# Four convolution layers on one core: a table of measured order times replaced by times derived from the stage table, and a 2-element multiply moved from ScalarE to GpSimd

## The chip, the cores and the metric

The kernel runs on one core of one Trainium2 chip. The metric is the device time of one execution in microseconds (us).

## The reference, cut to what matters

Sixteen images `x` of 256 channels by 32x32 pixels go through four layers. Each adds its output to `x`, and each takes a group norm over 32 groups first.

```
x = x + L0(gn(x))   # 1x1 conv -> q; softmax(q q^T) q over the channels
x = x + L1(gn(x))   # t = relu(group_norm(1x1 conv)); 3x3 kernels made per pixel from t, times shifted values
x = x + L2(gn(x))   # depthwise 3x3, relu, prune by channel maximum, 1x1 conv, relu, prune
x = x + L3(gn(x))   # deformable conv: depthwise 3x3, layer norm, gelu -> 9 offsets and masks for 16 groups,
                    # bilinear sampling of the 1x1-projected image at those points, 1x1 conv
```

Everything is float32.

## The kernel before, in words

Every engine has one in-order instruction stream, written by three Python generators that are woven together. In pass `b` (from -1 to 16) the streams are:

- `side(b+1)`: all of layers 0 to 2 of image b+1, and layer 3 up to the offsets and masks.
- `taps(b)`: for image b, 18 *rows of weights* (units u = 0 to 17, two halves of nine) that hold the bilinear weights of the sampled neighbourhood, and the few sampled points that lie far away.
- `sample(b-1)`: for image b-1, in four quarters, the sampling as matmuls with those weights, the output projection and the final sum.

A generator yields a number, the *step* at which its next piece of work is to stand. `weave` always takes the stream whose next step is smallest; with equal steps the order is sample, taps, side. A step is no time: it only fixes each engine's order. An engine waits at its next instruction until the semaphores allow it, and all behind it waits too.

The stage table `STEP` is: gn0 -3, L0 3, L1 19, dyn 28, L2 39, pw 48, L3 52, ln 63, om 68, sparse 76, end 80. `side` takes its steps from it alone.

The pieces of a unit u, with the names used below:

- *build u* (VectorE, L1158 to L1186): up to three multiplies L1174 and two adds L1185 of 128x1344 elements into `spread`. A row with three taps near has five such instructions, with two taps three, with one tap one. Units 0 and 9 first multiply all of `hatx` by the mask (L1166). It waits until row u-2 has been kept. `BUILD_AT` gives two steps, one for the first three instructions, one for the rest.
- *sum u* (TensorE, L716 to L723): six matmuls with the identity into PSUM bank 1. It waits for build u and keep u-1.
- *keep u* (ScalarE, L1405 to L1419): two copies into a ring of two slots (L1414, L1417). It waits for sum u and until the stores of row u-2 have landed in DRAM.
- *store u* (the SP queue, L485 to L497): eight transfers to `taps_dram`, L496.

The pieces of a quarter: *band load* (SP queue, `load_band`, L429 to L442: eight transfers of 384 KB, L438, and four of 128 KB, L441; it waits until the quarter before has been sampled), *chunk load* (L511), *sample* parts 0 and 1 (TensorE, 64 matmuls each, L746), *evict* 0 and 1 (ScalarE, L1430), *one-hot* (VectorE, L1197), *project* (TensorE, 20 matmuls, L757 and L758), *result* (VectorE, two instructions, L1203) and *out store* (SP queue, L518).

The pieces of `side` that matter here: the group norm takes moments on VectorE (L838 to L845), a matmul (L534), five small VectorE instructions ending in the variance (L854), a power of -0.5 on GpSimd (L1450), on ScalarE two one-column multiplies for the shift (L1296) and two 128x1024 normalizing activations (L1300). In stage dyn, 36 products on TensorE (L606, two matmuls each) fill four PSUM banks in turn, and VectorE empties each with L904 and adds with L913. In stages L2 and L3 `replicate` (SP queue) issues 24 transfers of the normed image (L450), then follow depthwise matmuls (L674) and their evictions (L1349 in L2, L1369 in L3). In L2 the maximum over the evicted image (L923) decides on the pruned weights of the pointwise product. In L3 the normed image is copied (L1363) and projected (L629), the bias is added (L948), and after the depthwise matmuls the layer norm's mean (L538), square, variance and reciprocal (L959) follow. In stage om eight products L653 give the offsets and masks.

## Time and profile before

| | |
|---|---|
| runs | 5396.79 us median of 3 (5389.92 to 5414.26) |
| the profiled execution | 5396.79 us, span 5394.9 us |
| granted TensorE clock, mean | 0.848 of 2.4 GHz |
| VectorE busy | 3911.5 us, 73% |
| TensorE busy | 3745.0 us, 69% |
| ScalarE busy | 1698.0 us, 31% |
| hardware DMA queue | 652.48 MB, 46.7% of the 16 engines' span |

The span is the time from the first to the last instruction that the profiler recorded on the core; the device time has 1.89 us more around it. Busy shares are means over the whole span.

### The profile page before, as it was taken

How to read it: one execution, taken by the hardware profiler on the slowest of the kernel's cores; microseconds unless marked ns; L12 is line 12 of the kernel's file. 1: busy time of each engine (PE TensorE's matmuls, PEld its weight loads, DVE VectorE, ACT ScalarE, POOL GpSimd, SP SyncE). 2: the span in 40 equal slices, each digit the busy share in tenths (PEclk: the TensorE clock that was granted, in tenths of full speed). 3: DMA queues.
4: the chain of work that ended last, by engine and by line, in shares of the span. 5: the costliest groups of instructions: out<-in, count | busy, mean ns of one | idle time of the engine just before them, and what ended most of it. 6: DMA issues, size and time to landing. Idle time of an engine off the chain costs nothing.

```text
span 5394.9 us, 53362 instructions
## 1 busy us (share of the span) xinstructions
PE 3745.0 (69%) x19572; PEld 2021.7 (37%) x19572; DVE 3911.5 (73%) x5203; ACT 1698.0 (31%) x2273; POOL 372.0 (7%) x229
## 2 busy tenths in 40 slices
PE   5466576777767677776767777676777767677543
PEld 2232334434343343434334343434434343433332
DVE  5377786868778686877868688786868878686642
ACT  1242333324233332423333242333324233322310
POOL 0010100001010000101000010100001000000001
PEclk9778798988979898897989889798988979798676
DMA  9324345354534536453453645345364544536463
GB/s 421 90 54 87 91 111 147 71 148 117 143 99 108 147 73 151 117 140 102 108 146 72 153 117 139 102 105 141 73 159 117 130 112 96 138 85 151 117 151 89
DMA packets 656870, 663.35 MB, mean 123 GB/s; under 512 B 476064, under 2 KB 557984, under 8 KB 652640
## 3 DMA queue, kind: packets, MB, share of 16 engines
q1 hardware_dynamic: 652624, 652.48, 46.7%
q0 software_dynamic: 3984, 7.45, 0.5%
q8 instruction: 155, 2.54, 0.2%
q14 instruction: 107, 0.88, 0.0%
HBM read 280.10 MB, written 275.78 MB: 103 GB/s over the span
## 4 chain that ended last, share of the span: by engine, by line
DVE 38%; PE 20%; SPq 19%; ACT 10%; issue 7%; DMA 4%; POOL 2%; DVEq 0%; POOLq 0%; ACTq 0%
SPq L450 8%; SPq L496 6%; DVE spread L1185 5%; DVE work L913 5%; DVE partial L1174 5%; DVE work L904 4%; PE ps L653 4%; PE ps L538 4%; SPq L438 4%; DVE spread L1174 3%; DMA near<-img_dram 3%; PE ps L606 2%; POOL small L1450 2%; PE ps L721 2%; DVE work L959 2%
## 5 line engine op out<-in xcount | busy, mean ns | idle before, releaser
L1414 ACT ACTIVATE partial<-spread 128x128 f32<-128x128 f32 x288 | 125.2, 435 | 1715.8 <-PE ps L723 1423.6
L606 PE MATMUL ps<-work,w2x 128*128 128x512 f32 x1152 | 550.0, 611 | 140.6 <-DVE work L904 129.5
L721 PE MATMUL ps<-spread,cst 128*128 128x448 f32 x576 | 342.8, 682 | 382.1 <-DVE spread L1185 281.8
L1185 DVE TENSOR_TENSOR spread<-spread,partial 128x1344 f32<-128x1344 f32 x384 | 598.3, 1558 | 13.2
L1174 DVE TENSOR_TENSOR partial<-haty,hatx 128x1344 f32<-128x1344 f32 x384 | 596.7, 1554 | 5.5
L1174 DVE TENSOR_TENSOR spread<-haty,hatx 128x1344 f32<-128x1344 f32 x288 | 445.4, 1556 | 157.0 <-ACT partial L1417 70.3
L904 DVE SCALAR_TENSOR_TENSOR work<-ps,cols,qx 128x512 f32<-128x512 f32 x576 | 405.3, 746 | 15.2 <-PE ps L606 5.5
L746 PE MATMUL ps<-band,near 128*16 128x96 f32 (+1 forms) x8192 | 260.8, 288 | 190.0 <-DMA near<-img_dram 142.3
L606 PEld LDWEIGHTS ps<-work,w2x 128*128 128x128 f32 x1152 | 200.9, 188 | 489.6 <-DVE work L904 373.9
L1450 POOL TENSOR_TENSOR small<-small,cst 128x2 f32<-128x2 f32 (+1 forms) x80 | 193.5, 2418 | 2702.3 <-DVE small L854 2702.3
L653 PE MATMUL ps<-wts,work 128*128 128x432 f32 x512 | 229.7, 616 | 185.4 <-ACT work L1384 185.4
L757 PE MATMUL ps<-samp,wout 128*128 128x256 f32 x1024 | 302.5, 448 | 78.8 <-ACT samp L1430 78.8
L538 PE MATMUL ps<-xp,wts 128*128 128x512 f32 x640 | 308.3, 626 | 34.5 <-ACT xp L1300 17.9
L746 PEld LDWEIGHTS ps<-band,near 128*16 128x16 f32 x8192 | 222.9, 107 | 259.2 <-issue 189.5
L913 DVE TENSOR_TENSOR work<-work 128x1024 f32<-128x1024 f32 x256 | 313.6, 1225 | 8.7
L721 PEld LDWEIGHTS ps<-spread,cst 128*128 128x128 f32 x576 | 105.0, 216 | 522.4 <-DVE spread L1185 351.2
L1417 ACT ACTIVATE partial<-ps 128x448 f32<-128x448 f32 x288 | 292.8, 1017 | 0.0
L722 PE MATMUL ps<-spread,cst 128*128 128x384 f32 x576 | 288.6, 589 | 0.0
L723 PE MATMUL ps<-spread,cst 128*128 128x384 f32 x576 | 278.1, 569 | 0.0
L757 PEld LDWEIGHTS ps<-samp,wout 128*128 128x128 f32 x1024 | 230.4, 230 | 126.5 <-ACT samp L1430 83.5
L674 PE MATMUL ps<-qx,wdw 96*32 96x512 f32 (+1 forms) x768 | 210.5, 708 | 69.7 <-DMA mout<-xp 69.7
L538 PE MATMUL ps<-qx,work 128*128 128x512 f32 x512 | 232.4, 608 | 16.7 <-DVE work L928 16.0
(242 smaller groups left out, 5877.8 us busy)
## 6 DMA issues: line engine op xcount, KB each, us to landing
band<-taps_dram SPq DMA_DIRECT2D x512, 384.0 KB
taps_dram<-partial SPq DMA_DIRECT2D x1280, 48.0 KB
work<-xp SPq DMA_DIRECT2D x384, 132.0 KB, 2.6
near<-img_dram SPq DMA_DIRECT2D x256, 128.0 KB
qx<-xp SPq DMA_DIRECT2D x192, 132.0 KB, 2.7
img_dram<-band SPq DMA_DIRECT2D x6, 4096.0 KB, 42.8
taps_dram<-band SPq DMA_DIRECT2D x6, 4096.0 KB, 87.4
om_now<-om SPq DMA_DIRECT2D x32, 576.0 KB, 4.8
```

The source lines that it names most:

```text
L450: sp.dma_start(copies(k, j)[dx * QUAD:(dx + 1) * QUAD, :], xp[j * QUAD:(j + 1) * QUAD, k, dx:dx + SHIFT]).then_inc(s_rep[k], 16)
L496: sp.dma_start(cells, ring[b * XP + first:b * XP + last, r, :].rearrange("p (r c) -> p r c", r=REACHED))\
L538: mm = pe.matmul(bank(b), w(k), t(k), start=(k == 0), stop=(k == K - 1))
L606: pe.matmul(bank(4 + i % 4), w2x[:, half, tap, :], tr[:, h * HALF:(h + 1) * HALF], start=True, stop=True).then_inc(s_w, 1)
L653: mm = pe.matmul(bank(4 + t % 4, OM), acc[:, k, t * P:(t + 1) * P], wt("om_w", k), start=(k == 0), stop=(k == K - 1))
L721: pe.matmul(bank(1, inner), ident, parts[:, 1, :], start=True, stop=False)
L746: mm = pe.matmul(o, near[:, j, g * CG:(g + 1) * CG], band[:, :, j, a:z, g, :], start=(c == 0 and j == 0), stop=(j == JB - 1), skip_group_c ...
L757: pe.matmul(o, wout[:, gq, half * P:(half + 1) * P], samp[:, gq, :], start=(gq == 0), stop=False)
L904: vec.scalar_tensor_tensor(out=t.rearrange("p (h w) -> p h w", w=W), in0=bank(4 + i % 4).rearrange("p (h w) -> p h w", w=W), scalar=col("b ...
L913: vec.tensor_tensor(o, o, work[:, 3 * N:4 * N], ALU.add).then_inc(s_v, 1)
L1174: return build(vec.tensor_tensor(o, haty[:, :, 3 * i:3 * i + 3, :].rearrange("p e j a -> p j e a"), cells, ALU.mult))
L1185: done = build(vec.tensor_tensor(total, total, spare, ALU.add))
```

## The change: what it does

It has two parts.

**Order.** The written-out step lists are replaced by lists computed from `STEP`. Both halves of a build stand together. Keep u stands 0.2 steps behind sum u, and store u 0.4 behind. One-hot, chunk load, the later band loads and the out store follow from the steps of sample, evict and result. The first band load of image n moves from pass n+1 (`sample`, step 1.924) to pass n (`taps`, step om + 6 = 74). Worked out, the new steps are:

```
          before                                       after
build     2.404 2.539 4.283 6.571 9.805 11.42          -0.7 4 5 7 9 11
 (first)  15.972 24.763 28.628                         14 23.5 28.2
          41.103 41.133 41.521 42.026 48.331           42.5 43 43.5 44 49
          55.051 56.792 58.065 60.236                  55.5 58 59 65
sum       0.145 4.19 6.403 9.391 11.763 12.304         0.9 5.6 6.6 8.6 10.6 12.6
          19.694 26.758 37.656                         15.6 25.1 29.8
          42.274 42.947 44.644 46.663 50.762           43.6 43.8 44.5 45.5 50.6
          56.309 57.411 60.424 63.061                  57.1 59 60.2 66.6
sample    12.675/18.357 37.446/38.233                  20.1/25.5 41/42
          51.121/53.373 71.692/75.936                  54/55 73/74
evict     14.677/16.014 38.61/39.32                    22.5/27.3 42.1/43.5
          52.705/56.707 68.405/74.49                   55.1/57.2 73.6/76
project   22.833 40.269 56.694 73.895                  29.5 44.5 57.6 76.5
result    23.35 47.45 58.26 80.338                     31.1 48 62 80
band load 1.924 20.961 43.046 56.015                   74 (a pass earlier) 27.8 44.0 57.7
hats 1    35.165                                       29
```

**Shift.** In the group norms of `x` the product of negative mean and reciprocal deviation, two one-column `Copy` activations on ScalarE and a semaphore of its own, becomes one 128x2 multiply on GpSimd behind the power. ScalarE then waits for that multiply alone.

```diff
+BUILD_AT = [STEP["gn0"] + 2.3] + [STEP["L0"] + i for i in (1, 2, 4, 6, 8, 11)] + [STEP["L1"] + 4.5, STEP["dyn"] + 0.2] \
+    + [STEP["L2"] + 3.5, STEP["L2"] + 4, STEP["L2"] + 4.5, STEP["L2"] + 5, STEP["pw"] + 1, STEP["L3"] + 3.5, STEP["L3"] + 6,
+       STEP["L3"] + 7, STEP["ln"] + 2]
+SUM_AT = [at + 1.6 for at in BUILD_AT[:9]] + [STEP["L2"] + 4.6, STEP["L2"] + 4.8, STEP["L2"] + 5.5, STEP["L2"] + 6.5, STEP["pw"] + 2.6,
+    STEP["L3"] + 5.1, STEP["L3"] + 7, STEP["L3"] + 8.2, STEP["ln"] + 3.6]
...
+SAMPLE_AT = [STEP["L1"] + 1.1, STEP["L2"] + 2, STEP["L3"] + 2, STEP["om"] + 5]
+SECOND_AT = [STEP["L1"] + 6.5, STEP["L2"] + 3, STEP["L3"] + 3, STEP["om"] + 6]
...
@@ sync, taps
-                    yield STORE_AT[u]
+                    yield SUM_AT[u] + 0.4
...
+                yield FIRST_BAND_AT
                 for r in range(RING):
                     sp.wait_ge(s_w2[r], 16 * YB * ROWS_A_SLOT * (n + 1))
                 slot, uses = slot_of(n)
                 sp.wait_ge(s_imgw[slot], uses * 16 * TILES)
                 load_band(n, 0)
@@ sync, sample
-                    yield CHUNK_AT[quarter]
+                    at = SAMPLE_AT[quarter]
+                    yield at - 1
...
+                    yield EVICT_AT[quarter][1] + 0.5
                     if quarter < 3:
-                        yield BAND_AT[quarter + 1]
                         load_band(n, quarter + 1)
-                    yield STORED_AT[quarter]
+                    yield RESULT_AT[quarter] + 0.5
@@ vector, rows_of_weights
-                    yield BUILD_AT[u][0]
+                    yield BUILD_AT[u]
...
-                    for step, i in enumerate(TAPS_NEAR[u][1:]):
-                        if step:
-                            yield BUILD_AT[u][1]
+                    for i in TAPS_NEAR[u][1:]:
@@ vector, sample
-                    yield ONEHOT_AT[quarter]
+                    yield SAMPLE_AT[quarter] + 0.5
@@ scalar, group_norm
-                    ac.wait_ge(s_rstd, f * 5 + (1, 2, 4, 5)[i])
-                    for k in HALVES:
-                        act.activation(small[:, 54 + k:55 + k], small[:, 52 + k:53 + k], ACT.Copy, scale=small[:, 28 + k:29 + k])\
-                            .then_inc(s_shift, 1)
-                    ac.wait_ge(s_shift, f * 8 + 2 * i + 2)
+                    ac.wait_ge(s_rstd, f * 9 + (2, 4, 7, 9)[i])
@@ scalar, rows_of_weights
-                    yield KEEP_AT[u]
+                    yield SUM_AT[u] + 0.2
@@ gpsimd, rstd
+                    done = f * 9 + {1: 0, 2: 2, 3: 4, 4: 5, 5: 7}[stat]
                     po.wait_ge(s_var, f * 5 + stat)
                     pool.tensor_tensor(small[:, 28:28 + c], small[:, 24:24 + c], cst_("half")[:, 0:c], ALU.pow)\
                         .then_inc(s_rstd, 1)
+                    if stat != 3:
+                        po.wait_ge(s_rstd, done + 1)
+                        pool.tensor_tensor(small[:, 54:54 + c], small[:, 52:52 + c], small[:, 28:28 + c], ALU.mult)\
+                            .then_inc(s_rstd, 1)
```

## Rows read from the trace of the kernel before

**Rows 1.** The profile's page: busy shares, and the chain that ended last by engine.

```profile
PE 3745.0 (69%) x19572; PEld 2021.7 (37%) x19572; DVE 3911.5 (73%) x5203; ACT 1698.0 (31%) x2273; POOL 372.0 (7%) x229
...
DVE 38%; PE 20%; SPq 19%; ACT 10%; issue 7%; DMA 4%; POOL 2%; DVEq 0%; POOLq 0%; ACTq 0%
```

**Rows 2.** The chain in order of time: start us, us, what.

```profile
1180.51 14.51 PE ps L653 x32
...
4976.87 14.14 PE ps L653 x32
```

**Rows 3.** VectorE's timeline in one pass: start, us, instruction [idle before, releaser].

```profile
2793.57 0.87 DVE L1203 SCALAR_TENSOR_TENSOR res<-ps,cols,res 128x256 f32<-128x256 f32 x2
...
2801.86 4.35 DVE L1166 TENSOR_TENSOR hatx<-hatx,om 128x4032 f32<-128x4032 f32 x1
2807.08 3.03 DVE L1174 TENSOR_TENSOR spread<-haty,hatx 128x1344 f32<-128x1344 f32 x2 [0.87 <-DVE hatx L1166]
...
2814.53 1.56 DVE L1174 TENSOR_TENSOR spread<-haty,hatx 128x1344 f32<-128x1344 f32 x1 [1.37 <-ACT partial L1417]
...
2858.92 0.42 DVE L1107 COPY work<-ps 128x256 f32<-128x256 f32 x1 [2.77 <-PE ps L695]
...
2864.32 0.42 DVE L1156 COPY mixed<-ps 128x256 f32<-128x256 f32 x1 [2.67 <-PE ps L702]
...
3010.53 0.16 DVE L849 COPY small<-ps 128x4 f32<-128x4 f32 x1 [2.78 <-PE ps L534]
...
3063.47 6.55 DVE L959 RECIPROCAL work<-work 128x1024 f32<-128x1024 f32 x1 [7.83 <-ACT work L1378]
```

**Rows 4.** ScalarE's timeline in the same pass.

```profile
2789.22 1.16 ACT L1397 ACTIVATE qx<-keys 128x1152 f32<-128x1152 f32 x1 [7.57 <-DVE om L996]
...
2960.18 0.48 ACT L1296 ACTIVATE small<-small 128x1 f32<-128x1 f32 x2 [9.05 <-POOL small L1450]
...
2988.06 0.78 ACT L1349 ACTIVATE qx<-ps,cols 128x512 f32<-128x512 f32 x1 [1.74 <-PE ps L674]
...
3009.05 0.44 ACT L1414 ACTIVATE partial<-spread 128x128 f32<-128x128 f32 x1 [10.04 <-DMA taps_dram<-partial]
```

**Rows 5.** TensorE's timeline in the same pass.

```profile
2781.70 3.78 PE L757 MATMUL ps<-samp,wout 128*128 128x256 f32 x8 [5.34 <-ACT samp L1430]
...
2864.12 7.12 PE L538 MATMUL ps<-qx,work 128*128 128x512 f32 x16
...
2900.53 8.85 PE L606 MATMUL ps<-work,w2x 128*128 128x512 f32 x20 [0.69 <-ACT qx L1331]
```

**Rows 6.** The page's costliest groups: out<-in xcount, busy us, mean ns, idle before.

```profile
L721 PE MATMUL ps<-spread,cst 128*128 128x448 f32 x576 | 342.8, 682 | 382.1 <-DVE spread L1185 281.8
L904 DVE SCALAR_TENSOR_TENSOR work<-ps,cols,qx 128x512 f32<-128x512 f32 x576 | 405.3, 746 | 15.2 <-PE ps L606 5.5
L746 PE MATMUL ps<-band,near 128*16 128x96 f32 (+1 forms) x8192 | 260.8, 288 | 190.0 <-DMA near<-img_dram 142.3
L757 PE MATMUL ps<-samp,wout 128*128 128x256 f32 x1024 | 302.5, 448 | 78.8 <-ACT samp L1430 78.8
L913 DVE TENSOR_TENSOR work<-work 128x1024 f32<-128x1024 f32 x256 | 313.6, 1225 | 8.7
```

**Rows 7.** GpSimd's timeline in the same pass.

```profile
2802.03 4.73 POOL L1450 TENSOR_TENSOR small<-small,cst 128x2 f32<-128x2 f32 x1 [41.84 <-DVE small L854]
...
2880.64 0.72 POOL L1450 TENSOR_TENSOR small<-small,cst 128x2 f32<-128x2 f32 x1 [6.06 <-DVE small L854]
...
3011.43 1.93 POOL L1450 TENSOR_TENSOR small<-small,cst 128x2 f32<-128x2 f32 x1 [51.29 <-DVE small L854]
```

**Rows 8.** The SP queue's timeline in the same pass: issuing time of the transfers.

```profile
2978.43 8.61 SPq L496 DMA_DIRECT2D taps_dram<-partial  x16
2987.08 6.46 SPq L438 DMA_DIRECT2D band<-taps_dram  x8
2993.59 2.48 SPq L441 DMA_DIRECT2D near<-img_dram  x4
```

More of the change, by code:

```diff
@@ L76 @@
 TAPS_NEAR = [[i for i in range(3) if abs(u % D - R - (i - 1)) <= REACH] for u in range(UNITS)]
 BUILT = list(accumulate(2 * len(near) - 1 + (u % D == 0) for u, near in enumerate(TAPS_NEAR)))
-BUILD_AT = [(2.404, 2.529), (2.539, 3.184), (4.283, 5.047), (6.571, 7.31), (9.805, 11.41), (11.42, 11.43), (15.972, 18.559), (24.763, 28.485), (28.628, 28.731), (41.103, 41.123), (41.133, 41.143), (41.521, 41.899), (42.026, 42.68), (48.331, 48.714), (55.051, 55.061), (56.792, 56.895), (58.065, 58.085), (60.236, 62.112)]
@@ L80 @@
-SUM_AT = [0.145, 4.19, 6.403, 9.391, 11.763, 12.304, 19.694, 26.758, 37.656, 42.274, 42.947, 44.644, 46.663, 50.762, 56.309, 57.411, 60.424, 63.061]
-KEEP_AT = [2.481, 4.802, 5.901, 8.632, 10.817, 10.827, 18.717, 30.583, 37.959, 42.951, 43.188, 44.623, 48.429, 51.241, 57.005, 57.371, 61.201, 64.074]
-STORE_AT = [-6.09, 2.96, 4.646, 7.139, 8.951, 8.961, 19.557, 29.796, 39.505, 42.743, 42.98, 43.981, 46.644, 52.671, 57.39, 57.756, 61.09, 61.1]
-SECOND_HATS_AT = 35.165
-SAMPLE_AT = [(12.675, 18.357), (37.446, 38.233), (51.121, 53.373), (71.692, 75.936)]
@@ L85 @@
-ONEHOT_AT = [17.937, 34.544, 55.466, 64.717]
-CHUNK_AT = [8.974, 33.795, 48.536, 62.162]
-EVICT_AT = [(14.677, 16.014), (38.61, 39.32), (52.705, 56.707), (68.405, 74.49)]
-BAND_AT = [1.924, 20.961, 43.046, 56.015]
-PROJECT_AT = [22.833, 40.269, 56.694, 73.895]
-RESULT_AT = [23.35, 47.45, 58.26, 80.338]
-STORED_AT = [19.551, 39.583, 59.997, 69.883]
+SECOND_HATS_AT = STEP["dyn"] + 1
+FIRST_BAND_AT = STEP["om"] + 6
+SAMPLE_AT = [STEP["L1"] + 1.1, STEP["L2"] + 2, STEP["L3"] + 2, STEP["om"] + 5]
+SECOND_AT = [STEP["L1"] + 6.5, STEP["L2"] + 3, STEP["L3"] + 3, STEP["om"] + 6]
@@ L93 @@
+EVICT_AT = [(STEP["L1"] + 3.5, STEP["L1"] + 8.3), (STEP["L2"] + 3.1, STEP["L2"] + 4.5), (STEP["L3"] + 3.1, STEP["L3"] + 5.2),
+            (STEP["om"] + 5.6, STEP["om"] + 8)]
+PROJECT_AT = [STEP["dyn"] + 1.5, STEP["L2"] + 5.5, STEP["L3"] + 5.6, STEP["om"] + 8.5]
+RESULT_AT = [STEP["dyn"] + 3.1, STEP["pw"], STEP["ln"] - 1, STEP["end"]]
 POINTERS_AT, PLACES_AT, VALUES_AT, TURNED_AT, MIXED_AT = (STEP["L0"] + i for i in (1.5, 4.5, 8.5, 9.5, 11.5))
@@ L246, in build @@
         s_rstd = sem("s_group_rstd")
-        s_shift = sem("s_group_shift")
         s_norm = sem("s_normed")
@@ L497, in taps @@
                             .then_inc(s_w2[r], 16)
-            def sample(n):
-                yield BAND_AT[0]
+                yield FIRST_BAND_AT
                 for r in range(RING):
@@ L505, in sample @@
                 load_band(n, 0)
+            def sample(n):
+                slot, uses = slot_of(n)
                 for quarter in range(4):
-                    yield CHUNK_AT[quarter]
+                    at = SAMPLE_AT[quarter]
+                    yield at - 1
                     k = 4 * n + quarter
@@ L731, in sample @@
                     for part in range(2):
-                        yield SAMPLE_AT[quarter][part]
+                        yield (SAMPLE_AT, SECOND_AT)[part][quarter]
                         wait(pe, s_samp, 2 * at + part)
@@ L886, in side @@
                 yield STEP["L1"] + 8
-                ve.wait_ge(s_rstd, f * 5 + 3)
+                ve.wait_ge(s_rstd, f * 9 + 5)
                 link(vec.tensor_tensor(small[:, 40:41], col("t_gamma"), small[:, 28:29], ALU.mult))
```

## The prediction

> **What bounds the kernel now.** I read the page first. VectorE is busy 73% of the span, TensorE 69%, and the chain that ended last is shared by VectorE (38%), TensorE (20%), the SP queue (19%) and ScalarE (10%) [rows 1]. No engine is full, so what counts is who waits for whom, stage by stage. The chain in order of time gives the beat: the product of stage om comes back after (4976.87 - 1180.51) / 12 = 316.4 us [rows 2]. I then read one pass (2792 to 3110 us) on each engine's timeline and laid the new step numbers over it. A pass has a dense VectorE part (gn0 to the end of dyn) in which the builds fill every gap but a few: 1.37, 2.77 and 2.67 us are the larger ones [rows 3]. Behind it comes a part in which two replicates, two band loads, nine rows of stores and the image go through the one SP queue nearly back to back; [rows 8] show its middle. There the order of SP, ScalarE and TensorE sets the time, and VectorE waits, 7.83 us before the reciprocal for example [rows 3].
>
> **The change, part by part.** I count the delay per full pass. There are 14 passes with all three streams (b = 1 to 14).
>
> (a) *Last quarter.* Evict 1 moves behind the sign activation, which starts at 2789.22 and takes 1.16 us plus 0.2 for its sum [rows 4]; evict and project 3 follow it at about 2791. The project of this place began at 2781.70 and its first eight of 20 matmuls took 3.78 us [rows 5]; the mean of a project is 302.5/64 = 4.7 us and a little [rows 6], the one here some 7. It ends at 2798. VectorE is through with `take` at 2793.5 (result 3 ran there at once [rows 3]), and result 3 stands ahead of the next gn0, so VectorE waits 4.5 us where it had no wait. Of that it wins back about half of the 0.87 us that build 0 waited for the hats [rows 3], which come 0.6 later. **+4.0.**
>
> (b) *Attention.* Builds 1 to 5 keep their places. Pointers before build 2 hides the 1.37, and `turn` before sum 5 and mixed after build 6 remove the 2.77 and the 2.67 [rows 3]: -6.8, and the one-hot leaves (-0.35). But sum 6 now stands ahead of the attention product and waits for all of build 6 (five instructions of 1.56 us [rows 3]). Behind build 6 VectorE waits for sum 6 (342.8/288 x 1216/448 columns = 3.2 us on average [rows 6], 3.9 after an idle), then for the first quarter of the 7.12 us of products [rows 5], 1.8, then (1.8 - 0.75) three times: 8.9. **+1.8.**
>
> (c) *Group norm of L1.* There the power met an idle VectorE and took 0.72 us; at gn0 and gn3 it took 4.73 and 1.93 [rows 7]. At gn0 it ended at 2806.76, 0.55 us after L1166 beside it (2801.86 + 4.35 = 2806.21 [rows 3]): it stretches to the end of the large VectorE instruction that runs beside it. Build 7 now follows the variance at once. So the power takes 1.93, the multiply behind it meets the next instruction of 1.56 and ends at 3.7, against 0.72 + 0.48 for ScalarE's pair [rows 4]. **+2.4**, on the path to t.
> The Trainium skill (SBUF — State Buffer, Who interferes with whom) has a VectorE instruction with two SBUF inputs and a GpSimd one that reads SBUF exclude each other for a whole instruction. By that rule every moved multiply may pay one more VectorE instruction, 1.56 us a norm less the 0.5 of the pair.
>
> (d) *t.* Sum 7 and keep 7 now stand ahead of the relu on ScalarE. 3.2 for the sum [rows 6], 0.44 [rows 4] and about 1 for the keep's two copies, 2.2 of it beside work that was there. **+2.4.**
>
> (e) *dyn.* Project 0 (4.7) and sum 8 (3.2) move between the second and the third group of four products. 20 matmuls took 8.85 us [rows 5], so 16 are done at 7.1, and the next product comes after 7.1 + 4.7 + 3.2 = 15.0. VectorE has build 8 (1.56), eight L904 (405.3/576 = 0.70 each) and three L913 (1.22) [rows 6] to do: with the first wait, work to 11.2. It waits 3.8, and result 0 (0.87) now lies in the dense part, a one-hot (0.35, an estimate: 256 elements at the pace of L904's 512) leaves it. **+4.3.**
>
> (f) *gn2.* One-hot 1 comes between variance and L1166, which at gn2 stands beside the power as it does at gn0. The power (4.73 there [rows 7]) may slip through before it and the multiply take its place; or both pay. Bounds -0.2 and +1.6; I take **+0.5**, nearer to the first, since the one-hot has a single SBUF input.
>
> (g) *From replicate L2 to the reciprocal.* The largest. Before: replicate to 2978.43, stores 9 and 10, band load 2 from 2987.08 to 2996.07 [rows 8]. Now band load 2 comes ahead of store 9 (both at step 44.0, sample wins), thus from 2978.4 to 2987.4. Keep 11 stands ahead of the second eviction of h and needs store 9 landed. What a store behind a band load costs is in the trace: keep 13 waited 10.04 us until 3009.05 for the stores issued just behind the load that ended at 2996.07 [rows 4, 8], 13 us after its end. So store 9 lands at 2987.4 + 13 = 3000.4, keep 11 takes 1.4, and the two evictions end at 3003.3, against 2988.06 + 0.78 = 2988.84 [rows 4]: **+14.5**. Were the band load no obstacle and the landing free, store 9 would be through at 2987.4 + 4.3 (half of 8.61 [rows 8]), the evictions at 2994.7; then +5.8. I take the 13 us row, as it is the same transfers in the same order. Queued behind keep 11 are h, behind it L923, the pruned weights, the product, h2 and the group norm of L3. Project 1 (4.7) also moves in between the depthwise matmuls, but it ends sooner and hides under this wait. Behind it: gn3's matmul is ahead of sample 2, so the 2.78 us wait [rows 3] shrinks to under 1 (-1.9). The projection L629 comes behind evict 0 (0.5) and sample part 1 (260.8/128 = 2.0 [rows 6]): +2.5. From there TensorE does the same work as before in another order up to the mean, but sum 17 leaves the path between mean and variance (2.2 of its 3.2, as the square stays). **Together +12.9.**
>
> *Costed at nothing.* Steps of chunk loads and out stores: SP waits in front of them, most of all in dyn, where it has one row to store. The second hats at 29: ScalarE ran them in dyn already, they wait for build 8. The band load of the next image at step 74 (12 transfers, 8.9 us [rows 8]): SP waits there for the keys anyway; the om tables land behind it, and pointers stand after build 1. It leaves the stretch of stores in L0, where no wait for a store was on the path. Keep 17 behind store 15 and band load 3: under the 6.55 us reciprocal [rows 3]; without that cover up to 5 us. Renumbered semaphores: no time. The shift on GpSimd at gn0 hides behind sum 0, at gn3 the one-hot lets the power through, equal.
>
> *Sum.* 4.0 + 1.8 + 2.4 + 2.4 + 4.3 + 0.5 + 12.9 = 28.3 us a pass, 14 times 396. Pass 0 has (b), (c), (d): +6. The last image's first band load starts before its out store: -3. The profiled execution took 5396.79 us, which is also the median: 5396.8 + 399 = **5796 us**.
>
> A rule on the other side of (g): by the Trainium skill (DMA: Bandwidth & Descriptors, Two DMAs through the same engine are not ordered) descriptors of one queue start in order but are pipelined. The trace agrees with the first half: the store behind the load waited 13 us.
>
> **The rivals.**
> - *A store does not queue behind a band load.* Against it stands the 10.04 us wait [rows 4]. For it: here the load starts while the replicate's data is mostly through, so it may drain sooner. (g) falls by 14.5 - 5.8 = 8.7, all by 122: 5674 us.
> - *Later stages absorb half.* Gaps that I add may be one gap: if VectorE is late by (a) to (e), SP reaches gn2 with nothing queued, and sample and band parts find TensorE idle. 14 us a pass: 5595 us. Against it: the waits follow each other through in-order queues and each was worked out with the others in.
> - *The lock takes its full price.* Each moved multiply and power pays 1.56 more in gn2 and gn3, 3.1 a pass: 5840 us. For it: the 1.93 and 4.73 [rows 7]. It is the rule named under (c).
> - *Nothing moves.* Builds fill the new gaps, as VectorE has 3911.5/16 = 244 us of work in a beat of 316 [rows 1, 2]: 5397 us. Only possible if TensorE and ScalarE reorder freely, which they don't.
> - *Faster.* One mechanism: removing the three gaps of (b), 6.8 us a pass. It decides only if attention is not held by sum 6, that is, if build 6 ends before the exponentials do; and if (g) is hidden. 14 x 6.8 = 95: 5302 us. It turns as soon as the other terms exceed 6.8, and (a) and (e) alone are 8.3.
>
> **How the numbers follow.** Forecast 0.57, no queueing 0.18, half absorbed 0.10, lock 0.08, nothing 0.03, faster 0.04. The range goes from 5620 (no queueing, and (b) and (d) at half) to 5890 (all high bounds and 2 us a pass for TensorE at its lower clock after longer idles). Half a per cent, 27 us, is about what a measurement tells from no change; slower by more than that has 0.93.
>
> **What would show it.** The beat of om rises to 344 to 345 us. Result 3 waits some 4.5 us for L758, VectorE waits near 4 us inside dyn for L606, keep 11 waits over 10 us for `taps_dram` ahead of the second L1349, and L923's second wait grows by 12 to 15. The two GpSimd instructions of L1's norm take near 4 us together. Wrong if the beat grows by less than 15, or if stores behind band load 2 land within 2 us.

## The result and the profile after

| | before | after |
|---|---|---|
| median | 5402.69 us of 4 (5389.92 to 5414.26) | 5747.83 us of 4 (5739.59 to 5752.39) |
| profiled execution | 5396.79 us, span 5394.9 | 5757.05 us, span 5755.2 |
| granted TensorE clock, mean | 0.848 | 0.821 |

The ratio is 1.0637, with a 95% interval of 1.0608 to 1.0668: the change makes the kernel slower by 6.4%, 345 us. The prediction was 5796 us with a range of 5620 to 5890.

The page of the changed kernel, first its busy shares and then the chain that ended last by engine:

```profile
PE 3724.8 (65%) x19572; PEld 2036.4 (35%) x19572; DVE 3914.6 (68%) x5203; ACT 1659.7 (29%) x2145; POOL 410.3 (7%) x293
...
DVE 38%; PE 32%; ACT 10%; SPq 9%; issue 6%; POOL 3%; DMA 3%; DVEq 0%; ACTq 0%; POOLq 0%
```

Against [rows 1] the engines do the same work: VectorE 3914.6 us for 3911.5, TensorE 3724.8 for 3745.0. What grew is the time in which they wait. In the chain TensorE rises from 20% to 32% and the SP queue falls from 19% to 9%. The chain in order of time has the beat:

```profile
1239.53 13.80 PE ps L652 x32
...
5355.70 13.95 PE ps L652 x32
```

(5355.70 - 1239.53) / 12 = 343.0 us, against 316.4 [rows 2]: +26.6 a pass. The whole 360.3 us between the two spans is, from one product of om to the next: -3.7 up to the first (240.06 against 243.72), +10.0 in pass 0, +372.4 in the 14 full passes, and -18.5 behind the last one, which started 399.5 us before the end instead of 418.0. The full passes of the changed kernel are not alike: most take 340.7 to 342.1 us or 344.0 to 345.0. The one read below takes 344.8 us, one of the long ones.

VectorE's timeline in the pass that answers to [rows 3]: start, us, instruction, and in brackets the idle time before it and what ended it.

```profile
2992.71 0.88 DVE L1200 SCALAR_TENSOR_TENSOR res<-ps,cols,res 128x256 f32<-128x256 f32 x2 [5.01 <-PE ps L757]
...
3053.66 0.42 DVE L1106 COPY work<-ps 128x256 f32<-128x256 f32 x1 [0.53 <-PE ps L694]
...
3070.95 0.75 DVE L875 SCALAR_TENSOR_TENSOR x<-ps,small,x 128x512 f32<-128x512 f32 x1 [6.33 <-PE ps L537]
...
3120.60 1.61 DVE L903 SCALAR_TENSOR_TENSOR work<-ps,cols,qx 128x512 f32<-128x512 f32 x2 [3.30 <-PE ps L605]
...
3211.35 1.22 DVE L922 TENSOR_REDUCE small<-qx 128x1 f32<-128x1024 f32 x1 [15.23 <-ACT qx L1342]
...
3232.29 0.16 DVE L848 COPY small<-ps 128x4 f32<-128x4 f32 x1 [0.68 <-PE ps L533]
...
3286.05 6.55 DVE L958 RECIPROCAL work<-work 128x1024 f32<-128x1024 f32 x1 [5.83 <-ACT work L1371]
```

Result 3, which had no wait, now has 5.01 us. The 2.77 us ahead of `work` are 0.53. The first group of dyn behind project 0 has 3.30. The maximum over the second half of h waits 15.23. The 2.78 us at gn3 are 0.68.

ScalarE and TensorE in the same pass:

```profile
3208.90 0.42 ACT L1407 ACTIVATE partial<-spread 128x128 f32<-128x128 f32 x1 [19.83 <-DMA taps_dram<-partial]
...
3209.91 1.40 ACT L1342 ACTIVATE qx<-ps,cols 128x512 f32<-128x512 f32 x2
```

```profile
2985.06 3.78 PE L756 MATMUL ps<-samp,wout 128*128 128x256 f32 x8 [14.62 <-ACT samp L1423]
...
3086.94 8.66 PE L537 MATMUL ps<-xp,wts 128*128 128x512 f32 x16 [3.38 <-ACT xp L1293]
...
3210.25 1.83 PE L720 MATMUL ps<-spread,cst 128*128 128x448 f32 x2 [10.96 <-ACT partial L1410]
...
3214.44 7.98 PE L537 MATMUL ps<-qx,work 128*128 128x512 f32 x16
```

Project 3 starts at 2985.06, behind the sign activation, as (a) had it. Keep 11 waits 19.83 us for the stores of row 9, and the second half of h is evicted behind it. On TensorE the same keep holds sum 12 for 10.96 us, and the pointwise products stand behind sum 12: two queues are held by one landing.

The SP queue and the windows of that wait show why it is so long. First the issuing times of the transfers, then stretches of the same time: start and end, us, busy time and instructions of each engine, granted clock, mean busy share of the 16 DMA engines, GB/s. The engines stand in the order TensorE, TensorE's weight loads, VectorE, ScalarE, GpSimd.

```profile
3179.77 7.68 SPq L447 DMA_DIRECT2D work<-xp  x12
3187.50 6.46 SPq L435 DMA_DIRECT2D band<-taps_dram  x8
3194.00 2.48 SPq L438 DMA_DIRECT2D near<-img_dram  x4
3196.53 23.20 SPq L493 DMA_DIRECT2D taps_dram<-partial  x32
```

```profile
3196.00:3200.00 4.00, 3.30 (x32) 0.78 (x24) 0.12 (x1) 0.00 (x0) 0.00 (x0) 1.00 0.93 239
3200.00:3204.00 4.00, 0.00 (x0) 0.00 (x0) 0.00 (x0) 0.00 (x0) 0.00 (x0) 0.83 0.79 252
3204.00:3209.00 5.00, 0.00 (x0) 0.00 (x0) 0.00 (x0) 0.10 (x1) 0.00 (x0) 0.50 0.84 181
```

The band load is issued when the last piece of the replicate is (3187.5), ahead of store 9; store 9 is issued at 3196.5 and keep 11 begins 12.4 us after that. TensorE finishes its depthwise products at the start of this time (the 3.30 us of the first window), and then no compute engine works until keep 11; the DMA engines are busy 79 to 93% at 181 to 252 GB/s. The load is 8 x 384 + 4 x 128 KB = 3.6 MB; as an estimate, at some 230 GB/s it takes about 16 us from 3187.5, so most of the wait is transfer time. When the load's own data had landed the trace does not show. Without the load ahead keep 11 begins 6.9 us after store 9 is issued (2776.65 to 2783.52, in band2_back below). So the load costs twice: the store is issued 9.0 us later, and it takes 12.4 us to land instead of 6.9.

GpSimd in the same pass, the power (L1444) and the multiply (L1448) of each norm:

```profile
3001.18 4.73 POOL L1444 TENSOR_TENSOR small<-small,cst 128x2 f32<-128x2 f32 x1 [46.94 <-DVE small L853]
3005.99 1.02 POOL L1448 TENSOR_TENSOR small<-small 128x2 f32<-128x2 f32 x1
...
3081.59 1.96 POOL L1444 TENSOR_TENSOR small<-small,cst 128x2 f32<-128x2 f32 x1 [2.72 <-DVE small L853]
3083.62 0.85 POOL L1448 TENSOR_TENSOR small<-small 128x2 f32<-128x2 f32 x1
...
3165.01 0.73 POOL L1444 TENSOR_TENSOR small<-small,cst 128x2 f32<-128x2 f32 x1 [66.88 <-DVE small L853]
3165.83 3.68 POOL L1448 TENSOR_TENSOR small<-small 128x2 f32<-128x2 f32 x1
```

### The passes cut at six points

The clearest reading of all kernels is the pass cut into stretches: from the reciprocal to the first normalizing activation of gn0, from there to that of the group norm of L1 (gn1), to the relu of t, to the norm of L2 (gn2), to that of L3 (gn3), and back to the reciprocal. Means over ten to twelve full passes, in us, worked out from the starts in each kernel's ScalarE and VectorE timelines:

| kernel | recip-gn0 | gn0-gn1 | gn1-relu | relu-gn2 | gn2-gn3 | gn3-recip | pass |
|---|---|---|---|---|---|---|---|
| before | 60.44 | 74.61 | 14.70 | 64.02 | 52.07 | 50.22 | 316.1 |
| after | 65.48 | 77.42 | 17.68 | 67.32 | 64.19 | 50.86 | 343.0 |
| shift_only | 59.97 | 74.54 | 14.71 | 64.53 | 52.95 | 49.70 | 316.4 |
| band2_back | 65.65 | 77.46 | 17.69 | 67.33 | 52.02 | 50.95 | 331.1 |
| project1_back | 65.33 | 77.40 | 17.67 | 67.32 | 63.26 | 50.59 | 341.6 |
| band2_project1_back | 64.92 | 77.34 | 17.64 | 67.32 | 51.08 | 50.02 | 328.3 |
| band2_early_in_before | 60.21 | 74.47 | 14.71 | 64.05 | 64.38 | 47.36 | 325.2 |
| evict3_back | 59.66 | 79.39 | 17.86 | 67.32 | 64.01 | 50.69 | 338.9 |
| project0_back | 65.42 | 77.41 | 17.68 | 63.98 | 63.82 | 50.64 | 339.0 |
| sum6_back | 65.41 | 68.49 | 18.72 | 67.32 | 63.46 | 50.52 | 333.9 |
| keep7_back | 65.49 | 75.53 | 14.71 | 77.35 | 63.12 | 50.65 | 346.8 |
| keep11_behind_h | 65.48 | 77.42 | 17.69 | 67.32 | 64.20 | 50.62 | 342.7 |
| keep11_sum12_back | 65.25 | 77.38 | 17.66 | 67.32 | 59.47 | 50.84 | 337.9 |
| all_back | 59.44 | 67.64 | 15.94 | 64.13 | 52.08 | 50.41 | 309.6 |

The 26.9 us of the change are 5.0 + 2.8 + 3.0 + 3.3 + 12.1 + 0.6. One mark needs care: in the changed kernel gn0's normalizing activation starts 1.65 us behind VectorE's first build (3007.04 against 3005.39), in the kernel before only 0.3 (2807.39 against 2807.08). So of the 5.0 us in recip-gn0 the first build sees 3.8, and the rest comes out of gn0-gn1 again. Each kernel below is read from its row.

### The profile page after: what moved, and what is told of

The parts are those of the page before. It is cut to its first block, busy times and chain, and to the rows that moved or that the text cites. A ratio compares the mean times of both kernels' runs of the same rounds, so it can differ in the third digit from the quotient of the medians.

```text
span 5755.2 us, 53298 instructions
## 1 busy us (share of the span) xinstructions
PE 3724.8 (65%) x19572; PEld 2036.4 (35%) x19572; DVE 3914.6 (68%) x5203; ACT 1659.7 (29%) x2145; POOL 410.3 (7%) x293
## 4 chain that ended last, share of the span: by engine, by line
DVE 38%; PE 32%; ACT 10%; SPq 9%; issue 6%; POOL 3%; DMA 3%; DVEq 0%; ACTq 0%; POOLq 0%
PE ps L537 10%; DVE spread L1182 5%; DVE partial L1173 5%; SPq L447 4%; DVE work L912 4%; PE ps L652 4%; DVE work L903 3%; DVE spread L1173 3%; PE ps L673 3%; PE ps L605 3%; PE ps L628 2%; SPq L493 2%; SPq L435 2%; DVE stats L837 2%; PE ps L720 2%
## 5 line engine op out<-in xcount | busy, mean ns | idle before, releaser
L1293 ACT ACTIVATE xp<-x,small 128x1024 f32<-128x1024 f32 x128 | 151.9, 1234 | 1159.6 <-POOL small L1448 1159.6
L745 PE MATMUL ps<-band,near 128*16 128x96 f32 (+1 forms) x8192 | 328.6, 336 | 224.5 <-ACT samp L1423 139.8
L756 PE MATMUL ps<-samp,wout 128*128 128x256 f32 x1024 | 280.0, 422 | 209.3 <-ACT samp L1423 209.3
L537 PE MATMUL ps<-xp,wts 128*128 128x512 f32 x640 | 322.0, 650 | 84.4 <-ACT xp L1293 62.0
L745 PEld LDWEIGHTS ps<-band,near 128*16 128x16 f32 x8192 | 266.8, 125 | 289.3 <-ACT samp L1423 155.4
L1444 POOL TENSOR_TENSOR small<-small,cst 128x2 f32<-128x2 f32 (+1 forms) x80 | 139.0, 1738 | 2976.0 <-DVE small L853 2976.0
L533 PE MATMUL ps<-small,cst 128*128 128x4 f32 (+1 forms) x160 | 41.2, 328 | 438.2 <-DVE small L844 427.2
L756 PEld LDWEIGHTS ps<-samp,wout 128*128 128x128 f32 x1024 | 216.1, 214 | 268.5 <-ACT samp L1423 213.8
```

The source lines that it names most:

```text
L537: mm = pe.matmul(bank(b), w(k), t(k), start=(k == 0), stop=(k == K - 1))
L745: mm = pe.matmul(o, near[:, j, g * CG:(g + 1) * CG], band[:, :, j, a:z, g, :], start=(c == 0 and j == 0), stop=(j == JB - 1), skip_group_c ...
L756: pe.matmul(o, wout[:, gq, half * P:(half + 1) * P], samp[:, gq, :], start=(gq == 0), stop=False)
```

## The experiments

Times are medians; ratios are to the kernel before on the same chip, with 95% intervals.

**shift_only: the multiply alone.** The kernel before with all its orders, and only the power's follow-up moved from ScalarE to GpSimd.

```diff
-                    ac.wait_ge(s_rstd, f * 5 + (1, 2, 4, 5)[i])
-                    for k in HALVES:
-                        act.activation(small[:, 54 + k:55 + k], small[:, 52 + k:53 + k], ACT.Copy, scale=small[:, 28 + k:29 + k])\
...
+                    if stat != 3:
+                        po.wait_ge(s_rstd, done + 1)
+                        pool.tensor_tensor(small[:, 54:54 + c], small[:, 52:52 + c], small[:, 28:28 + c], ALU.mult)\
```

> The kernel before with only the shift moved to GpSimd, its order as it was. My theory: the moved multiply costs in the norms what its second instruction adds behind the power, less ScalarE's 0.5 us pair, and only where a VectorE instruction stands beside it: 0 to 1 us a norm, of which gn0 hides. So 0 to 30 us slower in all, 5400 to 5430 us, and the change's 345 us are the order's. Rival (the lock takes its full price, each norm pays 1.6 us more, four norms, 15 images): 5490 us or more.

Measured: 5398.2 us, ratio 0.9996 (0.9981 to 1.0011). The shift by itself costs nothing. The time lies just under the expected 5400 to 5430. The rival with the full price of the lock is out for this order of the work; what the change pays in L1 comes from the build that its order sets beside the pair (keep7_back, below).

**band2_back: band load 2 behind store 9 again.** The changed kernel, with one step of one transfer group put back:

```diff
-                    yield EVICT_AT[quarter][1] + 0.5
+                    yield EVICT_AT[quarter][1] + (0.8 if quarter == 1 else 0.5)
```

> The changed kernel with one queue position undone: band load 2 again behind stores 9 and 10 on the SP queue (step 44.3 for 44.0). My theory (store 9 lands only when the band load ahead of it has been drained, keep 11 waits for it, h and the pruned weights behind keep 11): keep 11 no longer waits about 20 us, the second eviction of h follows the depthwise matmuls at once, some 11 us sooner in each of 14 passes: about 5595 us. Rival (TensorE's order sets that time, project 1 between the depthwise matmuls): at most 2 us a pass, 5720 us or more.

Measured: 5590.68 us, ratio 1.0350 (1.0323 to 1.0377), so 157 us of the 345. The stretch gn2-gn3 goes from 64.19 to 52.02, to what it was before (52.07). The issue of stores 9 and 10 on this kernel's SP queue, and ScalarE's timeline in that stretch:

```profile
2776.65 9.19 SPq L493 DMA_DIRECT2D taps_dram<-partial  x16
...
2783.52 0.46 ACT L1407 ACTIVATE partial<-spread 128x128 f32<-128x128 f32 x1 [5.64 <-DMA taps_dram<-partial]
...
2785.64 0.78 ACT L1342 ACTIVATE qx<-ps,cols 128x512 f32<-128x512 f32 x1 [0.80 <-PE ps L673]
2788.17 0.78 ACT L1342 ACTIVATE qx<-ps,cols 128x512 f32<-128x512 f32 x1 [1.75 <-PE ps L673]
```

Keep 11 still stands ahead of the second half of h, but it waits 5.64 us instead of 19.83, and the eviction behind it now waits for its own matmuls. The position of the keep is harmless as long as the landing is early.

**project1_back: project 1 behind the second eviction of h.**

```diff
-PROJECT_AT = [STEP["dyn"] + 1.5, STEP["L2"] + 5.5,
+PROJECT_AT = [STEP["dyn"] + 1.5, STEP["L2"] + 6.2,
```

> The changed kernel with project 1 behind the second depthwise product instead of ahead of it (step 45.2 for 44.5). My theory: hidden, as keep 11 waits for the transfer anyway: 5748 us, within 10. Rival (TensorE's order is what delays h): 4.7 us a pass sooner, 5682 us.

Measured: 5750.95 us, ratio 1.0654 (1.0626 to 1.0682): nothing, as expected. Project 1 is hidden under keep 11's wait.

**band2_project1_back: both.**

> Both positions undone at once: band load 2 behind stores 9 and 10, and project 1 behind the second depthwise product. With the wait of keep 11 gone (beat 331.1 us, 5591 us), project 1 is no longer hidden: my theory says 4.6 us a pass sooner than with the band load alone, 5525 us, although the same move alone gave nothing (5751 us). Rival (the SP queue's own work is what bounds this stretch then): 5580 to 5600 us.

Measured: 5550.42 us, ratio 1.0282 (1.0260 to 1.0303), 40 us less than band2_back. With the cover gone, project 1's place costs 2.8 us a pass (331.1 to 328.3), some in gn2-gn3 and in the two stretches behind. That is less than the 4.7 us of the project's matmuls; neither expectation was met, the number lies between them. "Costs nothing" was true of the changed kernel only.

**band2_early_in_before: the suspected cost put into the kernel before.**

```diff
-BAND_AT = [1.924, 20.961, 43.046, 56.015]
-STORED_AT = [19.551, 39.583, 59.997, 69.883]
+BAND_AT = [1.924, 20.961, 42.74, 56.015]
+STORED_AT = [19.551, 43.1, 59.997, 69.883]
```

> The converse on the kernel before: only band load 2 moved ahead of stores 9 and 10 (its out store follows as before). My theory: the second eviction of h comes 13 us later and 11 to 13 us of that stay in the beat: 14 times, 5550 to 5585 us. Rival (the delay needs the other changes too, the slack of the old order takes it in): 5400 to 5450 us.

Measured: 5511.46 us, ratio 1.0202 (1.0175 to 1.0228). The wait appears in full; ScalarE's timeline of this kernel:

```profile
3061.98 0.43 ACT L1414 ACTIVATE partial<-spread 128x128 f32<-128x128 f32 x1 [17.34 <-DMA taps_dram<-partial]
```

gn2-gn3 grows from 52.07 to 64.38, as in the changed kernel (64.19). But gn3-recip shrinks from 50.22 to 47.36, so 9.1 us a pass remain of 12.3. The order before has 2.9 us of slack behind gn3 that the delay uses; in the changed kernel this slack is not there, and the same delay is paid in full. The expectation had the mechanism, and its lower end was 39 us too high.

**evict3_back: eviction 1 and project 3 of the last quarter ahead of the keys.**

```diff
-            (STEP["om"] + 5.6, STEP["om"] + 8)]
+            (STEP["om"] + 5.6, STEP["om"] + 6.5)]
-PROJECT_AT = [..., STEP["L3"] + 5.6, STEP["om"] + 8.5]
+PROJECT_AT = [..., STEP["L3"] + 5.6, STEP["om"] + 6.6]
```

> The changed kernel with evict 1 of the last quarter ahead of the sign activation again (om + 6.5 for om + 8) and project 3 behind it (om + 6.6). My theory (step a): result 3 waits for nothing, the next gn0 starts 5 us sooner, of which the hats give 0.8 back: 4.2 us a pass, 5690 us. Rival (the attention part of the pass swallows it, as sum 6 and build 6 only wait elsewhere): 5735 us or more.

Measured: 5702.93 us, ratio 1.0561 (1.0538 to 1.0585), 45 us less. recip-gn0 falls by 5.8 us, to the 60 of before, but gn0-gn1 grows by 2.0. GpSimd's multiply at gn0 shows most of the reason:

```profile
2976.58 0.19 POOL L1448 TENSOR_TENSOR small<-small 128x2 f32<-128x2 f32 x1
```

It takes 0.19 us in an idle of VectorE, instead of 1.02 beside a build, and the normalizing activation starts together with VectorE's first build (both at 2976.81), no longer 1.65 us behind it. So 1.65 of the 2.0 us are the mark between the two stretches. VectorE's first build comes 4.2 us sooner, and from there to the statistics of L1's norm the pass is 0.2 us longer. 4.1 us a pass remain, where (a) had +4.0.

**project0_back: project 0, result 0 and sum 8 at the end of dyn.**

```diff
-PROJECT_AT = [STEP["dyn"] + 1.5,
+PROJECT_AT = [STEP["dyn"] + 9.5,
-RESULT_AT = [STEP["dyn"] + 3.1,
+RESULT_AT = [STEP["dyn"] + 10.1,
-SUM_AT = [at + 1.6 for at in BUILD_AT[:9]] +
+SUM_AT = [at + 1.6 for at in BUILD_AT[:8]] + [STEP["dyn"] + 9.6] +
```

> The changed kernel with project 0 and sum 8 behind the last products of dyn (steps dyn + 9.5 and 9.6), result 0 behind the update of x. My theory (step e): VectorE's wait of 3.3 us in the middle of dyn and a 0.9 us start loss go, result 0 stays in the dense part: 3.3 to 3.9 us a pass, 5693 to 5702 us. Rival (TensorE only shifts the same work into gn2, where the norm is waited for): within 10 us of 5748.

Measured: 5701.34 us, ratio 1.0565 (1.0539 to 1.0590), 46 us less. relu-gn2 is 63.98, as before (64.02). TensorE's timeline of this kernel has the 20 products in one piece again, 8.85 us as in [rows 5]:

```profile
3089.40 8.85 PE L605 MATMUL ps<-work,w2x 128*128 128x512 f32 x20 [0.69 <-ACT qx L1324]
```

**sum6_back: sum 6 behind the attention products.**

```diff
-SUM_AT = [at + 1.6 for at in BUILD_AT[:9]] +
+SUM_AT = [at + 1.6 for at in BUILD_AT[:6]] + [STEP["L0"] + 15.5] + [at + 1.6 for at in BUILD_AT[7:9]] +
```

> The changed kernel with sum 6 behind the attention products (step L0 + 15.5 for 15.6 - 3 + ..., that is 18.5 for 15.6). My theory (step b): the products no longer wait for build 6; VectorE's 6.3 us wait for them and three of 0.9 us go, about 6.5 to 8 us a pass: 5636 to 5657 us. Rival (mixed and the exponentials come late too, and what is won is lost at the norm of L1): 5700 us or more.

Measured: 5633.15 us, ratio 1.0446 (1.0422 to 1.0470), 115 us less. gn0-gn1 falls from 77.42 to 68.49, that is to 6.1 us **less** than before the change. The pass falls by 9.1 in the trace, whose execution was the fastest of the four (5615.73 us); 115 us are 8.2 a pass. So (b) is two large numbers of opposite sign, as the prediction had it: the three gaps that the change closes, and sum 6, for which 8.9 us had been worked out.

**keep7_back: build 7 behind t's statistics, keep 7 behind the relu.**

```diff
-    [STEP["L1"] + 4.5, STEP["dyn"] + 0.2]
+    [STEP["L1"] + 5.8, STEP["dyn"] + 0.2]
-                    yield SUM_AT[u] + 0.2
+                    yield SUM_AT[u] + (2.8 if u == 7 else 0.2)
```

> The changed kernel with build 7 behind t's statistics and the keep of sum 7 behind the relu on ScalarE, as before. Theory A (steps c and d as predicted, 2.4 us each a pass, of which the delay of the products by build 7 and of the relu by sum 7 and keep 7 are the movable part): 3 us a pass, 5748 - 42, about 5706. Rival B (the delay of c is GpSimd's multiply stretched by the build beside it, and it meets another VectorE instruction anyway): within 10 us of 5748.

Measured: 5855.91 us, ratio 1.0844 (1.0824 to 1.0865), 108 us **more**. Both theories missed. The table says where: gn0-gn1 falls by 1.9 and gn1-relu by 3.0, so the part that the experiment was made for came out as expected (4.9 us); but relu-gn2 grows by 10.0. ScalarE, TensorE and VectorE of this kernel in dyn:

```profile
3150.09 4.77 ACT L1281 ACTIVATE hatx<-om,cst 128x576 f32<-128x576 f32 x7 [1.68 <-DVE spread L1173]
3154.90 3.56 ACT L1285 ACTIVATE hatx<-hatx 128x4032 f32<-128x4032 f32 x1
3158.37 4.75 ACT L1281 ACTIVATE haty<-om,cst 128x576 f32<-128x576 f32 x7
3163.15 3.56 ACT L1285 ACTIVATE haty<-haty 128x4032 f32<-128x4032 f32 x1
3166.62 0.41 ACT L1407 ACTIVATE partial<-spread 128x128 f32<-128x128 f32 x1
...
3167.96 1.83 PE L720 MATMUL ps<-spread,cst 128*128 128x448 f32 x2 [8.04 <-ACT partial L1410]
...
3172.81 1.61 DVE L903 SCALAR_TENSOR_TENSOR work<-ps,cols,qx 128x512 f32<-128x512 f32 x2 [13.19 <-PE ps L605]
```

Keep 7 came to step 29.2, and the second hats stand at 29: 16.5 us of ScalarE between the relu and the keep. Sum 8 needs the bank that keep 7 frees and stands in the middle of the products of dyn, so TensorE waits 8.04 us and VectorE 13.19. A place behind the hats in ScalarE's order, two tenths of a step later, is worth 10 us a pass. GpSimd and the clock in the same kernel, for (c):

```profile
3128.67 0.72 POOL L1444 TENSOR_TENSOR small<-small,cst 128x2 f32<-128x2 f32 x1 [2.73 <-DVE small L853]
3129.47 0.19 POOL L1448 TENSOR_TENSOR small<-small 128x2 f32<-128x2 f32 x1
...
3132.00:3139.00 7.00, 6.88 (x16) 2.94 (x16) 3.03 (x6) 1.15 (x3) 0.00 (x0) 1.00 0.00 0
```

Without a build beside it the pair takes 0.72 + 0.19 us, with one beside it 1.96 + 0.85 (after): 1.9 us more. And the 16 products of L1's projection run at a granted clock of 1.00, 2.4 GHz. In the changed kernel they do not:

```profile
3087.00:3091.00 4.00, 4.00 (x6) 1.83 (x7) 0.00 (x0) 0.36 (x1) 0.00 (x0) 0.62 0.00 0
3091.00:3095.00 4.00, 4.00 (x10) 1.70 (x9) 1.82 (x5) 0.60 (x1) 0.00 (x0) 1.00 0.00 0
```

There TensorE had been idle for 3.38 us before them, where it is 1.51 us in keep7_back and 0.22 in the kernel before, and the first 4 us are granted 0.62, a mean between the two levels: six matmuls in 4 us, then ten in 4 us. They take 8.66 us where they take 7.14 in the other two kernels. This is the half of (c) that the prediction did not have.

**keep11_behind_h: keep 11 behind the second eviction of h, sum 12 left.**

```diff
-                    yield SUM_AT[u] + 0.2
+                    yield SUM_AT[u] + (0.8 if u == 11 else 0.2)
```

> The changed kernel with keep 11 moved on ScalarE behind the second eviction of h; sum 12 on TensorE stays where it is. The prediction had only ScalarE's queue behind keep 11. Theory A (from the trace of after: sum 12 stands ahead of the pointwise products on TensorE and needs the bank that keep 11 frees, so the same wait comes back on TensorE): within 15 us of 5748. Rival B (ScalarE's order is all of it): 11 us a pass less, 5748 - 154 = 5594.

Measured: 5759.74 us, ratio 1.0660 (1.0641 to 1.0679): nothing gained. TensorE's waits in this kernel over eleven passes (waited for, us in total, times, longest) have it; the wait went over whole.

```profile
PE ps L720 <- ACT partial L1410: 143.0, 22, 13.6
```

Its longest is 13.6 us where the changed kernel has 12.0. The prediction named ScalarE's queue alone behind keep 11; TensorE's was behind it too.

**keep11_sum12_back: sum 12 in between the pointwise products as well.**

```diff
-STEP["L2"] + 5.5, STEP["L2"] + 6.5,
+STEP["L2"] + 5.5, STEP["pw"] + 1.5,
```

> The same, and sum 12 moved in between the pointwise products, band load 2 still ahead of store 9. Theory A: the landing of store 9 is as late as in the changed kernel (20 us behind), but neither queue holds anything of the critical path behind it, so most of the gain of putting the band load back (10 us of 11 a pass) comes without touching the DMA order: 5600 to 5630. Rival B (the late landing is paid at the next keep or the next store whatever the order): above 5700.

Measured: 5692.36 us, ratio 1.0544 (1.0526 to 1.0563). Theory A had 5600 to 5630, B above 5700; it is between them and nearer to B. ScalarE's timeline of this kernel:

```profile
3164.01 0.78 ACT L1342 ACTIVATE qx<-ps,cols 128x512 f32<-128x512 f32 x1 [7.77 <-PE ps L673]
3166.53 0.78 ACT L1342 ACTIVATE qx<-ps,cols 128x512 f32<-128x512 f32 x1 [1.75 <-PE ps L673]
3177.52 0.42 ACT L1407 ACTIVATE partial<-spread 128x128 f32<-128x128 f32 x1 [10.21 <-DMA taps_dram<-partial]
...
3178.54 1.40 ACT L1347 ACTIVATE work<-ps,cols 128x512 f32<-128x512 f32 x2
```

h is now evicted when its matmuls are done, 29.7 us after gn2's norm (3137.58) instead of 41.8. But keep 11 still waits 10.21 us for the same landing, and the evictions of the pointwise product (L1347) stand behind it. gn2-gn3 is 59.47: of the 12.1 us of delay the compute engines' order wins 4.7 back, and the order of two transfers all of it.

**all_back: all costly positions put back, the rest of the change kept.** Band load 2, project 1, project 0 with result 0 and sum 8, eviction and project 3, sum 6, build 7 and keep 7, each as above.

```diff
-PROJECT_AT = [STEP["dyn"] + 1.5, STEP["L2"] + 5.5, STEP["L3"] + 5.6, STEP["om"] + 8.5]
-RESULT_AT = [STEP["dyn"] + 3.1,
+PROJECT_AT = [STEP["dyn"] + 9.5, STEP["L2"] + 6.2, STEP["L3"] + 5.6, STEP["om"] + 6.6]
+RESULT_AT = [STEP["dyn"] + 10.1,
-SUM_AT = [at + 1.6 for at in BUILD_AT[:9]] +
+SUM_AT = [at + 1.6 for at in BUILD_AT[:6]] + [STEP["L0"] + 15.5, STEP["L1"] + 7.4, STEP["dyn"] + 9.6] +
...
```

> The changed kernel with all the costly positions put back at once: band load 2 behind store 9, project 1 behind the second eviction of h, project 0, result 0 and sum 8 at the end of dyn, eviction and project 3 before the keys, sum 6 behind the attention products, build 7 behind t's statistics and keep 7 behind the relu. What stays of the change: pointers, turn and mixed at their new steps, the multiply on GpSimd, the early first band load, second hats at 29, the one-hots. Theory A (the costs are separate waits in a row, so they add up): 5747.8 less 197, 46, 45 and 115, which were measured, and some 40 for the two that were not, gives about 5300, which is under the kernel before (5402.7) by the gaps of VectorE that the change closes in attention (6.8 us a pass) and the 18.5 us of the tail. Rival B (the positions share one stretch of slack; once one is back the others give less): between 5380 and 5420, the kernel before.

Measured: 5301.7 us median of 5 (5290.47 to 5307.7), ratio 0.9822 (0.9808 to 0.9837). It beats both kernels, the one before by 1.8%, and theory A had about 5300. The chain in order of time:

```profile
1169.14 13.93 PE ps L652 x32
...
4882.82 13.93 PE ps L652 x32
```

(4882.82 - 1169.14) / 12 = 309.5 us, 6.9 less than before. Between the two traces the 14 full passes are 93.7 us shorter, and behind the last om come 405.8 us instead of 418.0; these two are the 106 us by which the profiled executions differ (5290.47, the fastest of the five, against 5396.79). The medians differ by 97. The table gives the place: gn0-gn1 is 67.64 against 74.61, 7.0 us. Of the three gaps of [rows 3] (1.37 + 2.77 + 2.67 = 6.8) one of 0.53 us is left, ahead of `work`, so they are 6.3 of the 7.0; the rest was not taken apart. Every other stretch is within 1.3 us of the kernel before. Here keep 7 also stands behind the second hats and costs nothing (relu-gn2 64.13), since sum 8 no longer stands in the middle of dyn.

## Why the prediction was right, and where its steps missed

The time came out 48 us under the forecast of 5796, nearer to it than to the rivals at 5674 and 5840, and by the mechanisms named, with one term missed in (c), a sign in (f) and the tail. How near is in part luck: the misses of the steps, up to 1.2 us a pass, have both signs and nearly cancel. Point by point, in us a pass, the shift of the pass at 2941 to 3286 against the one at 2747 to 3063:

| step | predicted | measured in this pass | settled by |
|---|---|---|---|
| (a) last quarter | +4.0 | +4.25 | evict3_back, -4.1 |
| (b) attention | +1.8 | +2.8 | sum6_back, all_back |
| (c) norm of L1 to t's statistics | +2.4 | +3.1 | keep7_back |
| (d) to the first product of dyn | +2.4 | +1.4 | keep7_back, with (c) -4.9 |
| (e) dyn | +4.3 | +4.0 | project0_back |
| (f) norm of L2 | +0.5 | -0.7 | trace alone |
| (g) to the reciprocal | +12.9 | +13.7 | band2_back and five others |
| pass | +28.3 | +28.5 here, +26.6 mean of 14 | |

Over twelve passes of each kernel the same stretches have the means +3.8, +2.6, +3.1, +1.4, +4.0, -0.7 and +12.9: the pass of the table is a long one, mostly by its first and last step.

- **(a)** Result 3 waits 5.01 us, predicted 4.5, and 0.8 of it is won back ahead of the first build, predicted 0.4.
- **(b)** Both halves are there. Behind build 6 VectorE waits 6.33 us for the first of the attention products and 0.90, 0.97 and 0.96 for the next three, 9.2 in all (predicted 8.9); sum6_back wins 8.9. Of the three gaps, 6.81 us, 0.53 is left ahead of `work`, which the prediction put at nothing. These two are 0.8 of the 1.0 by which the step missed.
- **(c)** Two misses of opposite sign. GpSimd's pair is stretched by the build beside it, as the prediction had it, but it ends 2.9 us after its start (3081.59 to 3084.47) and not 3.7: from the variance to the normalizing activation the pass grows by 1.65 us, where +2.4 was predicted. Missing was that the products behind it have a lower granted clock in their first 4 us, after an idle of 3.38: 8.66 against 7.14 us, and t's statistics come 1.6 us later after the norm. The prediction had the clock in the upper end of its range only.
- **(d)** +2.4 was too much: sum 7 and keep 7 took the relu's place for 1.4 us only. (c) and (d) together were predicted at 4.8; moving both back gave 4.9.
- **(e)** VectorE waits 3.30 us for the products behind project 0 and sum 8, predicted 3.8.
- **(f)** The sign is wrong and the value lies outside its bounds (-0.2 to +1.6). The one-hot moves the start of the mask's multiply from 0.17 us ahead of the power's to 0.09 us behind it (3165.01 and 3165.10). The power then takes 0.73 us, and GpSimd's multiply lasts until the end of the mask's multiply (3.68), so the pair is done 4.6 us behind the variance (3164.93 to 3169.51), where before the power of 4.74 and ScalarE's 0.48 took 5.4. The prediction named this way, as its lower bound, and sized it at -0.2.
- **(g)** Keep 11's wait was predicted at over 10 us and is 19.83. The landing 13 us behind the band load, taken from the row of keep 13, is 12.4. The second eviction of h is 13.6 late, predicted 14.5. VectorE's wait for it (L922) grew from 5.45 to 15.23 us, by 9.8, where the prediction's sign was 12 to 15: VectorE came to it 3.9 us later itself, mostly by a wait of 3.64 us for a keep ahead of the build at 3179.22. gn3's wait falls by 2.1 (predicted 1.9). What the step missed is TensorE's queue: sum 12 and the pointwise products hang on the same keep. It changes no number here, since h is as late, but it decides what a repair is worth (keep11_behind_h: nothing).
- **Pass 0**: +10.0, predicted +6. In that pass gn0-gn1 and gn1-relu together grow by 4.9 us and gn3-recip by 3.7; why the last one grows stays open.
- **The tail**: predicted -3, measured -18.5. It is missed by 15 us, more than any other term but the passes (24). Behind the last om VectorE's wait ahead of the mask's multiply fell from 12.01 to 2.40 us; the rows of VectorE's timeline, first of the kernel before, then of the changed one:

```profile
5117.41 4.36 DVE L1166 TENSOR_TENSOR hatx<-hatx,om 128x4032 f32<-128x4032 f32 x1 [12.01 <-ACT hatx L1288]
```

```profile
5482.93 4.36 DVE L1165 TENSOR_TENSOR hatx<-hatx,om 128x4032 f32<-128x4032 f32 x1 [2.40 <-ACT hatx L1285]
```

Between the last two of these multiplies of the mask lie 99.8 us before (from 5017.6) and 82.6 after (from 5400.3), so 17.2 of the 18.5 us are there; with the order of before and the moved multiply alone (shift_only) it is 99.8 as well, and with the costly positions put back (all_back) 83.4. The second hats stand there at step 29 instead of 35.165; that these are the cause is argued from the wait and not shown. The prediction costed them at nothing by the full pass, and did not go through the last one. The band load that starts early is in the same stretch; the two were not separated.

Against the predicted sum of 399 us the spans differ by 360.3: 24 less in the 14 passes (28.3 against 26.6), 15 in the tail and 4 in the first stretch, 4 more in pass 0. The median of after lies 9 us under its profiled execution, which makes the 48. The beat is 343.0 us, where 344 to 345 had been named as a sign.

The rivals. *A store does not queue behind a band load* is refuted by the 19.83 us and by band2_back; the windows show the DMA engines full meanwhile. The Trainium skill (DMA: Bandwidth & Descriptors, Two DMAs through the same engine are not ordered) has descriptors of one queue start in order: the trace fits it, as store 9, issued 9.0 us behind the load's first transfer, took 12.4 us to land instead of 6.9. *The lock at full price*: shift_only shows no cost at all, and in the changed kernel the pair is stretched by 1.9 us at L1's norm. By the Trainium skill (SBUF — State Buffer, Who interferes with whom) the port pair that VectorE and GpSimd share is an exclusive lock: the 0.72 + 0.19 us of the pair alone against 1.96 + 0.85 beside the builds fit it. That VectorE is held in its turn no row here shows: its 128x4032 multiply took 4.35 us whichever of the two began first. *Later stages absorb half*: partly seen, but not there: the changed kernel passes band2's 12.1 us on whole, the kernel before absorbs 2.9 of it. *Faster* was the mechanism of the three gaps; it exists, is worth 6.3 us a pass, and decides as soon as sum 6 and the others are out of the way. With them back the kernel takes 5301.7 us. That the rival had 5302 is partly chance: 12 us of all_back's gain are in the tail, which the rival did not count.
